# Two expert layers of a one-core hybrid block: routed rows scattered to their tokens and loaded straight, FFN weights split ahead

## The chip, the cores and the metric

The kernel runs on one core of a Trainium2 chip. The metric is the device time in microseconds of one execution. A second time stands beside it, the span of the profiled execution from its first instruction to its last.

## The reference, cut to what matters

Four batches of 512 tokens with 512 features go through causal attention with 16 heads, an expert FFN, latent attention (MLA) with 16 heads, and the same expert FFN again, each with a layer norm in front and a residual sum behind. The FFN is computed as follows.

```python
xf = x.reshape(-1, D)                      # 2048 tokens, D = 512
logits = xf @ gate_w                       # 8 experts
top_logits, top_idx = jax.lax.top_k(logits, 2)
top_gates = jax.nn.softmax(top_logits, axis=-1)
...
h = gelu(jnp.einsum('nd,edh->neh', xf, w1) + b1)      # 256 hidden
out_e = jnp.einsum('neh,ehd->ned', h, w2) + b2
routed = jnp.einsum('ne,ned->nd', gates, out_e)
shared = gelu(xf @ shared_w1 + shared_b1) @ shared_w2 + shared_b2
return (routed + shared).reshape(B, S, D)
```

## The kernel before, in words

Everything is float32 at near full precision: each operand is split into a high part and a low remainder, and each product is three TensorE products (`product`, L72 to L74, high x high, low x high, high x low). The activations `x` stay on chip as 16 tiles of 128 tokens. A **group** is half of them, 8 tiles, two batches.

Attention a (layer 0's, 0 to about 1083 us) loops over head pairs. Beside it, one of 16 pieces of the experts' weights is loaded, split by ACT (L798) and POOL (L806), and stored as `split_w`, and two arrays in DRAM, `sorted_x` and `sorted_y`, are filled with blanks.

An **FFN layer** (`ffn_tensor`, `ffn_scalar`, `ffn_vector`, `ffn_gpsimd`, `ffn_sync`, one instruction stream per engine) has these parts. The shared FFN is cut into two halves of 256 hidden units. The first half is computed ahead of the route, with up products (`up`), GELU (`hidden`), remainder (`rest`), down products (`down`) and the sum into `x` (`add`, L1392). Its weights are split on the way (`split_w1` L1271, `split_w2` on ACT, `rest_w1`, `rest_w2` on POOL). In between, TensorE forms the gate's logits (L1115), ACT takes them out (`logits`, L1299), TensorE turns them (L1123), and DVE picks the two largest (`pick_vector`), places tokens (`place_vector`, positions written at L1017) and writes the tile tables (`tables_vector`). This happens for one group, then for the other.

POOL writes the normalised rows of the eight tiles of a group into `m.stage` (`restage`, L1533), and scatters each tile twice, once per picked expert, to `sorted_x` by indirect DMA (`scatter`, L1541). The second group is restaged into the same buffers once the first group's rows have landed. POOL also issues the loads of the experts' weights (`load_slot`, L1546 to L1549, two slots of 2 MB).

The **route** (`route_tensor`, `route_scalar`, `route_vector`) runs over 39 tiles of 128 sorted rows. In tile i TensorE makes the up product, turns the rows of tile i+2 (L1216), makes the down product of tile i-1 and turns the hidden rows of tile i (L1234). SP loads rows (`load`, L1595) when an earlier tile's turn frees one of two buffers, and stores outputs to `sorted_y` (`store`, L1604). After the route come the second shared half for all four batches and the **combine**: POOL gathers the two outputs of each tile of tokens from `sorted_y` (L1509) through three buffers, DVE adds them with their gate weights (L1498). In layer 0 the latent projections of MLA (five per batch) follow, with the last two batches' combines between them; in layer 1 the result is stored (L1914, L1918).

The order of work is written out by hand in each engine's stream, and counts (semaphores) tie the streams together.

Of the kernel before, what the change touches and what calls it, by code (L numbers as in the profile page):

```python
# [32 lines left out]
B = 4  # L33
# [123 lines left out]
def norm_tile_vector(nc, dve, m, n, r, b, t):  # L157
# [4 lines left out]
    nc.vector.tensor_tensor(m.xT[LO][at], norm_bank(m, r, t)[:, :].rearrange("p (k n) -> p k n", k=KD),  # L162
# [8 lines left out]
def norm_tile_scalar(nc, act, m, n, r, b, t):  # L171
    act.wait_ge(n.turned, NT * (B * r + b) + t + 1)
    nc.scalar.activation(m.xT[HI][:, b, :, t * P:t * P + P],
                         norm_bank(m, r, t)[:, :].rearrange("p (k n) -> p k n", k=KD),
# [3 lines left out]
def norm_tile_tensor(nc, pe, m, n, r, b, t):  # L178
# [4 lines left out]
    for k in range(KD):  # L183
        last = nc.tensor.transpose(norm_bank(m, r, t)[:, k * P:k * P + P],  # L184
                                   m.xn[:, t % 2, k * P:k * P + P], m.ident[:, :])
# [64 lines left out]
def value_weights(m, part):  # L250
# [3 lines left out]
    return m.vw2[HI][:, :], m.vw2[LO][:, :]  # L254
# [198 lines left out]
def attend_scalar(nc, act, m, a, mla, free, first=nothing, mid=nothing, after=nothing, prepare=nothing):  # L453
# [35 lines left out]
    def step(h, odd, b, n1, new=True, mid=None, hook=nothing):  # L489
# [68 lines left out]
        if new and b == 2:  # L558
            prepare(h)
# [125 lines left out]
def attend_gpsimd(nc, pool, m, a, mla, prepare=nothing):  # L685
# [15 lines left out]
    def head(h, odd):  # L701
        if not mla:
# [7 lines left out]
            prepare(h)  # L710
# [39 lines left out]
def attend_sync(nc, sp, m, a, mla, w_dram, wo_dram, wv_dram=None, prepare=nothing):  # L750
# [12 lines left out]
    prepare(0)  # L763
    with sp.Fori(1, H // 2) as pair:
# [3 lines left out]
        prepare(2 * pair - 1)  # L768
        head(2 * pair + 1, 1)
        prepare(2 * pair)  # L770
    prepare(H - 1)


def prepare_sync(sp, m, wr, ws, xs_d, ys_d):
    blank = m.zeros.rearrange("p (r d) -> p r d", r=1).to_broadcast([P, BLOCKS // H, D])
    blanks = [t.rearrange("(p h r) d -> h p r d", p=P, h=H) for t in (xs_d, ys_d)]

    def prepare(j):

        if isinstance(j, int) and j == 0:  # L780
            sp.wait_ge(m.zeros_set, 1)
# [5 lines left out]
        sp.wait_ge(m.prep_lo, j + 1)  # L787
# [14 lines left out]
def prepare_gpsimd(nc, pool, m):  # L802

    def prepare(j):
        pool.wait_ge(m.prep_hi, j + 1)
        nc.gpsimd.tensor_tensor(m.raw_lo, m.raw, m.prep_hi_t.bitcast(F32), ALU.subtract).then_inc(m.prep_lo, 1)  # L806
    return prepare

# [31 lines left out]
def latent_tensor(nc, pe, m, l, f, input_ready, first):  # L840
    for b in range(B):
        input_ready(b)
        for c in range(KQ + 2):
            if b == 0 and c == 0:
                pe.wait_ge(l.w_lo, 1)
            if b == 0 and c == KQ - 1:
                pe.wait_ge(f.y_added, NT * B * SHARED)
            if b == 0 and c == KQ:
                pe.wait_ge(l.w_lo, 2)
# [23 lines left out]
def latent_scalar(nc, act, m, l, f, first, then):  # L873
    act.wait_ge(l.w_loaded, 16)
    act.wait_ge(f.up_done, KH * B * SHARED)
    nc.scalar.activation(m.w[HI][:, :], m.w_raw[:, :], ACT.Copy).then_inc(l.w_hi, 1)
    act.wait_ge(l.wkva_loaded, 16)
    act.wait_ge(f.y_done, NT * B * SHARED)
    nc.scalar.activation(m.wo1[HI][:, 0:768], m.wo_raw[:, 0:768], ACT.Copy).then_inc(l.w_hi, 1)
    for b in range(B):  # L880
# [10 lines left out]
        act.wait_ge(l.tok_done, b + 1)  # L891
        nc.scalar.activation(m.ctok[:, b, :], m.bank[7][:, :], ACT.Copy).then_inc(l.tok_out, 1)
# [5 lines left out]
def latent_vector(nc, dve, m, l, first):  # L898
    def rotary(b):
        dve.wait_ge(l.done, (KQ + 2) * (b + 1))  # L900
        ge(dve, l.rope_added, b)
# [17 lines left out]
def latent_gpsimd(nc, pool, m, l, a, then, gathered, combined):  # L919
    for p, (lo, hi, raw, n) in enumerate(((m.w[LO], m.w[HI], m.w_raw, 1536), (m.wo1[LO], m.wo1[HI], m.wo_raw, 768))):  # L920
        pool.wait_ge(l.w_hi, p + 1)
        nc.gpsimd.tensor_tensor(lo[:, 0:n], raw[:, 0:n], hi[:, 0:n].bitcast(F32), ALU.subtract).then_inc(l.w_lo, 1)
    for b in range(B):
        if b < 2:
            gathered(b)
# [7 lines left out]
        else:  # L933
            pool.wait_ge(l.w_lo, 2)
# [19 lines left out]
READ = 2  # L954
PICKED = 14
# [20 lines left out]

def pick_vector(nc, dve, m, g, L, q):
# [3 lines left out]

    at = slice(q * GT, (q + 1) * GT)

    def first_of_largest(top, pick):
# [3 lines left out]
        then(nc.vector.tensor_reduce(m.rank[:, :], pick, axis=AX.X, op=ALU.max))  # L988
        then(nc.vector.tensor_tensor(pick, pick, wide(m.rank[:, :]), ALU.is_equal))

    dve.wait_ge(g.logits_done, B * L + 2 * q + 2)
    halves = m.bank[4][:, 0:GT * 2 * E].rearrange("p (n e) -> p n e", e=2 * E)
# [3 lines left out]
    first_of_largest(m.top1[:, at], m.pick1)  # L996
    then(nc.vector.scalar_tensor_tensor(out=m.logits, in0=m.pick1, scalar=-FLT_MAX,
                                        in1=m.logits, op0=ALU.mult, op1=ALU.add))
    first_of_largest(m.top2[:, at], m.pick2)
# [35 lines left out]
TABLE = 2 * E + 16 + TILES  # L1035
# [3 lines left out]
def tables_vector(nc, dve, m, rt, L):  # L1039
# [3 lines left out]
    one = slice(0, 1)  # L1043
    total, need, incl, mask, over = m.totals[one, :], m.need[one, 4:4 + E], m.need[one, 12:12 + E], m.mask40, m.sorts
    then(nc.vector.tensor_tensor(total, m.base[one, 1, :], m.table[one, REGION], ALU.subtract))
    steps = m.table[one, STEPS16].rearrange("p (a j) -> p a j", a=1).to_broadcast([1, E, 16])
    wide_total = total.rearrange("p (e a) -> p e a", a=1).to_broadcast([1, E, 16])
    then(nc.vector.tensor_tensor(m.over16[one, :, :], wide_total, steps, ALU.is_gt))
    then(nc.vector.tensor_reduce(need, m.over16[one, :, :], axis=AX.X, op=ALU.add))
    then(nc.vector.tensor_tensor(m.scan[one, 0, 4:4 + E], need, m.need[one, 3:3 + E], ALU.add))  # L1050
    then(nc.vector.tensor_tensor(m.scan[one, 1, 4:4 + E], m.scan[one, 0, 4:4 + E], m.scan[one, 0, 2:2 + E], ALU.add))
    then(nc.vector.tensor_tensor(incl, m.scan[one, 1, 4:4 + E], m.scan[one, 1, 0:E], ALU.add))
    tiles = m.table[one, COUNT].rearrange("p (i a) -> p i a", a=1).to_broadcast([1, TILES, E - 1])
    ends = m.need[one, 12:12 + E - 1].rearrange("p (a e) -> p a e", a=1).to_broadcast([1, TILES, E - 1])
    needs = m.need[one, 4:4 + E - 1].rearrange("p (a e) -> p a e", a=1).to_broadcast([1, TILES, E - 1])
    then(nc.vector.tensor_tensor(mask[one, :, :], ends, tiles, ALU.is_le))
    then(nc.vector.tensor_reduce(over[one, 0, :], mask[one, :, :], axis=AX.X, op=ALU.add))
    then(nc.vector.tensor_tensor(mask[one, :, :], mask[one, :, :], needs, ALU.mult))
    then(nc.vector.tensor_reduce(over[one, 1, :], mask[one, :, :], axis=AX.X, op=ALU.add))
    then(nc.vector.tensor_tensor(over[one, 1, :], m.table[one, COUNT], over[one, 1, :], ALU.subtract))  # L1060
    then(nc.vector.scalar_tensor_tensor(out=over[one, 1, :], in0=over[one, 0, :], scalar=float(CAP // P),
                                        in1=over[one, 1, :], op0=ALU.mult, op1=ALU.add))
    nc.vector.tensor_copy(m.tab[one, E_AT:E_AT + 2 * TILES],
                          over[one, :, :].rearrange("p a n -> p (a n)")).then_inc(rt.tables_out, 1)
    nc.vector.tensor_copy(m.tab[one, END_AT:END_AT + E], incl).then_inc(rt.tables_out, 1)
# [3 lines left out]
TABLES = 12  # L1069


Y_BANK = [2, 5, 6, 7]
W1_PARTS = [slice(0, KD * HF // 2), slice(KD * HF // 2, KD * HF)]


def ffn_tensor(nc, pe, m, n, f, g, rt, L, tail=nothing):
    r, s0 = 2 * L + 1, 2 * B * L
    last_norm = NT * B * (r + 1)

    def up(s, e, b, j):  # L1080
        ge(pe, f.gelu_done, KH * s - KH + j + 1)
        for k in range(KD):
            if b == 0 and j == 0 and k % (KD // 2) == 0:
                pe.wait_ge(f.w1_lo, 2 * (SHARED * L + e) + 1 + k // (KD // 2))
# [5 lines left out]
    def down(u, tiles, ranked=0):  # L1090
        if tiles[0] == 0:
            pe.wait_ge(f.h_lo, KH * (u + 1))
            if u % B == 0:
                pe.wait_ge(f.w2_lo, u // B + 1)
        for t in tiles:
            if t == 3 and ranked:
                pe.wait_ge(g.placed, GROUPS * L + ranked)
            ge(pe, f.y_added, NT * u - NT + t + 1)
            for k in range(KH):
                at = slice(t * P, t * P + P)  # L1100
                last = product(nc, m.bank[Y_BANK[t]][:, :], m.hq[HI][:, u % 2, k, at], m.hq[LO][:, u % 2, k, at],
                               m.wo[HI][:, k, :], m.wo[LO][:, k, :], k == 0, k == KH - 1)
# [1069 lines left out]
```

## Time and profile before

| | |
|---|---|
| median of three runs | 2590.7 us (2590.31 to 2591.72) |
| profiled execution | 2590.89 us, span 2589.1 us, granted TensorE clock 0.962 |
| busy: PE, DVE, ACT, POOL | 2365.8, 1610.0, 1121.3, 685.3 us |
| layer 0: first routed tile's turn, last routed product | 1182.62, 1353.39 |
| layer 0: first MLA product | 1517.02 |
| layer 1: first routed tile's turn, last routed product, span end | 2339.48, 2512.83, 2589.1 |

PE is TensorE, DVE VectorE, ACT ScalarE, POOL GpSimd, SP SyncE, which here issues DMAs alone. Times in the rows are microseconds from the start of the span, where not marked ns. L1541 is line 1541 of the kernel. A name such as `stage<-sorted_x` is what an operation writes and reads.

### The profile page before, as it was taken

To read this page: it belongs to the slowest core of one execution; us is meant where nothing else is said; L and a number is where in the kernel's file an instruction comes from. 1 tells how busy PE (TensorE), PEld (TensorE's weight loads), DVE (VectorE), ACT (ScalarE), POOL (GpSimd) and SP (SyncE) were. 2 spreads that over 40 slices of the span, in tenths; PEclk is the share of its full clock that TensorE was granted. 3 is DMA by queue.
4 is the path that set the end of the run, shared out by engine and by line. 5 is a ranking of instruction groups with operands and counts; after the bars stand their busy time and mean duration, and the time that the engine had idled before them with its cause. 6 is when DMAs were issued, how large, how long until landed. Compare 5 with 4: busy or idle time off the path is not lost.

```text
span 2589.1 us, 41484 instructions
## 1 busy us (share of the span) xinstructions
PE 2365.8 (91%) x13138; PEld 2021.0 (78%) x13138; DVE 1610.0 (62%) x3598; ACT 1121.3 (43%) x2658; POOL 685.3 (26%) x586
## 2 busy tenths in 40 slices
PE   7999999999999999777995789999999999678994
PEld 6888888888888888555774668888888888556774
DVE  7555555555555555752435658888888888743335
ACT  4444444444444444523322246666666666513330
POOL 1101010101010100282003334444444443381014
PEclk9999999999999999888998899999999999888997
DMA  5323232323232322145642100000000000054745
GB/s 180 118 110 119 110 117 109 117 109 117 109 117 109 117 110 98 42 157 191 240 171 94 58 9 18 9 17 9 17 9 17 9 17 17 17 187 165 263 142 179
DMA packets 100051, 254.05 MB, mean 98 GB/s; under 512 B 8864, under 2 KB 8920, under 8 KB 95856
## 3 DMA queue, kind: packets, MB, share of 16 engines
q1 hardware_dynamic: 83568, 181.42, 19.6%
q0 software_dynamic: 16384, 71.35, 7.9%
q8 instruction: 57, 0.93, 0.2%
q14 instruction: 42, 0.34, 0.0%
HBM read 119.01 MB, written 133.73 MB: 98 GB/s over the span
## 4 chain that ended last, share of the span: by engine, by line
PE 80%; DVE 5%; DMA 5%; issue 5%; POOL 3%; ACT 1%; SPq 0%; DVEq 0%; ACTq 0%; POOLq 0%
PE bank L72 24%; PE bank L73 23%; PE bank L74 23%; PE bank L290 5%; DMA stage<-sorted_x 4%; PE bank L1216 2%; DMA stage<-sorted_y,pos 1%; DVE stats L123 1%; POOL sorted_x L1541 1%; DVE x L1498 1%; PE bank L184 1%; POOL stage L1533 1%; PE bank L1228 1%; DVE xn L148 1%; DVE xT_lo L162 1%
## 5 line engine op out<-in xcount | busy, mean ns | idle before, releaser
L590 DVE SCALAR_TENSOR_TENSOR x<-bank,inv,x 128x512 f32<-128x512 f32 x512 | 361.3, 744 | 174.2 <-PE bank L74 172.1
L600 DVE TENSOR_TENSOR hq_lo<-bank,hq_hi 128x512 fp32r<-128x512 f32 (+1 forms) x320 | 201.2, 637 | 270.2 <-ACT hq_hi L539 105.3
L72 PE MATMUL bank<-xT_hi,w_hi 128*128 128x512 f32 x880 | 355.8, 404 | 10.6 <-POOL pt_lo L1947 3.4
L481 ACT ACTIVATE s<-s,top 128x128 f32<-128x128 f32 (+3 forms) x512 | 282.0, 552 | 164.3 <-DVE top L582 164.3
L74 PE MATMUL bank<-xT_hi,w_lo 128*128 128x512 f32 x880 | 349.0, 397 | 0.0
L73 PE MATMUL bank<-xT_lo,w_hi 128*128 128x512 f32 x880 | 348.7, 396 | 0.0
L72 PE MATMUL bank<-wo_hi,hq_hi 128*128 128x512 f32 (+1 forms) x640 | 259.0, 405 | 8.4 <-DVE x L1392 6.7
L73 PE MATMUL bank<-wo_lo,hq_hi 128*128 128x512 f32 (+1 forms) x640 | 253.5, 396 | 0.0
L74 PE MATMUL bank<-wo_hi,hq_lo 128*128 128x512 f32 (+1 forms) x640 | 253.1, 395 | 0.0
L547 ACT ACTIVATE hq_hi<-bank 128x512 fp32r<-128x512 f32 x128 | 76.5, 597 | 390.3 <-PE bank L74 390.3
L582 DVE CUSTOM_DVE_ANT_0 s<-bank,mask 128x128 f32<-128x128 f32 (+3 forms) x512 | 216.7, 479 | 4.3 <-PE bank L74 4.3
L596 DVE TENSOR_TENSOR pt_lo<-bank,pt_hi 128x384 fp32r<-128x384 f32 (+1 forms) x384 | 206.2, 591 | 3.5 <-ACT pt_hi L487 3.4
L72 PEld LDWEIGHTS bank<-xT_hi,w_hi 128*128 128x128 f32 x880 | 168.9, 192 | 47.1 <-issue 5.8
L74 PEld LDWEIGHTS bank<-xT_hi,w_lo 128*128 128x128 f32 x880 | 168.2, 191 | 36.3
L73 PEld LDWEIGHTS bank<-xT_lo,w_hi 128*128 128x128 f32 x880 | 168.8, 192 | 34.7
L487 ACT ACTIVATE pt_hi<-bank 128x384 fp32r<-128x384 f32 (+1 forms) x384 | 174.8, 531 | 40.2 <-PE bank L290 39.7
L806 POOL TENSOR_TENSOR arena<-raw,arena 128x1024 fp32r<-128x1024 f32 x16 | 38.5, 2409 | 546.6 <-ACT arena L798 546.6
L1458 DVE TENSOR_TENSOR hq_lo<-bank,hq_hi 128x512 fp32r<-128x512 f32 x78 | 53.9, 691 | 207.3 <-ACT hq_hi L1348 207.3
L290 PE MATMUL bank<-ident,s 128*128 128x128 f32 x1280 | 163.9, 276 | 18.7 <-ACT s L481 18.7
L290 PEld LDWEIGHTS bank<-ident,s 128*128 128x128 f32 x1280 | 149.5, 142 | 36.8 <-ACT s L481 20.9
L72 PE MATMUL bank<-arena,hq_hi 128*128 x468 | 166.0, 355 | 3.4 <-DVE hq_lo L1463 2.3
L72 PEld LDWEIGHTS bank<-wo_hi,hq_hi 128*128 128x128 f32 x640 | 121.8, 190 | 53.5 <-DVE x L590 17.5
(227 smaller groups left out, 5692.4 us busy)
## 6 DMA issues: line engine op xcount, KB each, us to landing
sorted_x<-rb SPq DMA_DIRECT2D x16, 2304.0 KB, 11.5
sorted_y<-rb SPq DMA_DIRECT2D x16, 2304.0 KB, 16.7
arena<-split_w POOLq DMA_DIRECT2D x16, 2048.0 KB
stage<-sorted_x SPq DMA_DIRECT2D x78, 256.0 KB, 2.7
sorted_y<-stage SPq DMA_DIRECT2D x78, 256.0 KB, 3.1
split_w<-arena SPq DMA_DIRECT2D x32, 512.0 KB, 3.0
w_raw<-dram_wa SPq DMA_DIRECT2D x16, 512.0 KB, 3.7
raw<-dram_wr SPq DMA_DIRECT2D x16, 512.0 KB, 6.2
```

What stands on the lines that cost most here:

```text
L72: nc.tensor.matmul(out, hi, mov_hi, start=first, stop=False)
L73: nc.tensor.matmul(out, hi, mov_lo, start=False, stop=False)
L74: return nc.tensor.matmul(out, lo, mov_hi, start=False, stop=last)
L290: last = nc.tensor.transpose(m.bank[min(j, 2)][:, col:col + P], m.s[:, S_AT[t] + j * P:S_AT[t] + j * P + P], m.ident[:, :])
L481: nc.scalar.activation(at, at, ACT.Exp, bias=m.top[:, b, t:t + 1], scale=-1.0, accum_out=m.rowsum[:, b, t:t + 1]).then_inc(a.probs_ready, 1)
L487: nc.scalar.activation(m.pt_hi[:, dst:dst + n], m.bank[src][:, 0:n], ACT.Copy).then_inc(a.pt_hi, 1)
L547: nc.scalar.activation(m.o[HI][:, :], m.bank[5][:, :], ACT.Copy).then_inc(a.o_hi, 1)
L582: nc.vector.tensor_tensor_reduce(out=m.s[:, S_AT[t]:S_AT[t] + n], in0=out[:, 0:n], in1=m.mask[:, S - n:S], scale=-SCALE, scalar=FLT_MAX, o ...
L590: nc.vector.scalar_tensor_tensor(out=xt, in0=m.bank[6 + t % 2][:, :], scalar=m.inv[:, b, t:t + 1], in1=xt, op0=ALU.mult, op1=ALU.add).then ...
L596: nc.vector.tensor_tensor(m.pt_lo[:, dst:dst + n], m.bank[src][:, 0:n], m.pt_hi[:, dst:dst + n].bitcast(F32), ALU.subtract).then_inc(a.pt_ ...
L600: return nc.vector.tensor_tensor(out, bank, hi.bitcast(F32), ALU.subtract).then_inc(done, 1)
L1458: nc.vector.tensor_tensor(m.xsT[LO][:, i % 2, :], m.bank[T_BANK[i % 2]][:, :], m.xsT[HI][:, i % 2, :].bitcast(F32), ALU.subtract).then_inc ...
```

## The change

The change has several parts, and they touch all five FFN streams.

- **Outputs.** The output of a routed tile is written by POOL's indirect DMA to its tokens' rows of `routed_y` (`scatter_out`); padding rows go to a spare part. The row numbers come from two more columns of each sorted row (token and expert rank, rows of 514 elements; ACT writes them with seven small operations a layer), by two DVE operations of 128x1 per tile (`mark`). The combine reads whole batches that SP loads straight (`load_output`, 2 MB a batch); the gathers are gone.
- **Second group.** DVE writes its normalised rows into a second set of buffers at once, so that POOL restages eight tiles only. There are two `sorted_x`, one per layer, and no `sorted_y`. The fills are made in 24 pieces.
- **Weights.** Shared and latent weights join the experts' as pieces 16 to 23 of the split in attention a (three per head pair), and SP loads both parts. POOL waits at the start for all small loads before anything of attention a.
- **Queues.** Slots are loaded by SP instead of POOL, rows of tiles by ACT instead of SP (the first three by SP), through three buffers.
- **Order.** The shared second half begins before and in the first tile, and its second up product comes before the last tile's down product. Norm, pick and place steps are moved against each other. In layer 0 only batch 0 is combined before the latent projections; batch b+1 is combined, normed and turned inside batch b.

```diff
@@ ffn_tensor, around the route
+    up(B, 0, 0)
+    up(B, 0, 1)
+    down(3, (0, 1, 2, 3))
+    turn(0)
+    turn(1)
+    down(B, (0, 1))
...
+        if i:
+            route_down(i - 1, before)
+        else:
+            down(B, (2, 3))
         turn_hidden(i)
         before = slot
...
+    up(B + 1, 1, 0)
+    up(B + 1, 1, 1)
+    route_down(TILES - 1, before)
@@ ffn_scalar
+    def load(i):
+        act.wait_ge(rt.turned, i0 + i - RING + 1)
+        act.wait_ge(rt.marked, 2 * (i0 + i - RING + 1))
+        block = act.value_load(m.tab[0:1, R_AT + i:R_AT + i + 1], min_val=0, max_val=BLOCKS - 1)
+        load_rows(act, m, rt, xs_d, i, block)
...
+    load(RING)
+    for i in range(TILES):
         gelu(i)
-        if i + 2 < i0 + TILES:
+        if i + 2 < TILES:
             input_hi(i + 2)
...
+        if i + 1 + RING < TILES:
+            load(i + 1 + RING)
...
         hidden_hi(i)
@@ ffn_vector
+    place_vector(nc, dve, m, g, L, 0)
+    norm_start_vector(nc, dve, m, n, r, 3)
+    add(0)
...
+    pick_vector(nc, dve, m, g, L, 1)
+    rest(2, 0)
+    rest(2, 1)
+    place_vector(nc, dve, m, g, L, 1)
...
+            mark(i + 2)
@@ ffn_gpsimd
+        rows = m.stage[i] if i < GT else m.rows[:, i - GT, :]
         for k in range(2):
             nc.gpsimd.indirect_dma_start(xs_d, bass.IndirectOffsetOnAxis(ap=m.pos[:, k, i:i + 1], axis=0),
-                                         m.stage[i % GT], None).then_inc(rt.scattered, 16)
+                                         rows, None).then_inc(rt.scattered, 16)
...
+    def scatter_out(i):
+        pool.wait_ge(rt.marked, 2 * (i0 + i + 1))
+        pool.wait_ge(rt.y_out, i0 + i + 1)
+        nc.gpsimd.indirect_dma_start(ys_d, bass.IndirectOffsetOnAxis(ap=m.ids[:, i % IDS:i % IDS + 1], axis=0),
+                                     m.yb[i % RING], None).then_inc(rt.y_stored[i % RING], 16)
...
+    for i in range(2 * GT):
+        scatter(i)
+    for i in range(TILES):
+        scatter_out(i)
@@ ffn_sync, behind the route
+    for j in range(RING):
+        sp.wait_ge(rt.y_stored[j], 16 * PER_SLOT * (L + 1))
+    for b in range(B - 1):
+        load_output(b)
+    sp.wait_ge(f.up_done, KH * (s0 + 2 * B))
+    after()
+    sp.wait_ge(f.y_done, NT * (s0 + 2 * B))
+    load_output(B - 1)
@@ program, POOL, ahead of attention a
+            pool.wait_ge(small_loaded, SMALL)
+            nc.gpsimd.tensor_copy(m.blank[:, D:ROW], m.table[:, PAD]).then_inc(m.zeros_set, 2)
@@ program, order of the latent batches
-        later = dict(zip([(2, t) for t in range(NT)] + [(3, t) for t in range(NT)],
-                         [(0, 3), (1, 0), (1, 1), (1, 2), (1, 3), (2, 0), (2, 1), (2, 2)]))
+        later = {(b + 1, t): (b, t) for b in range(B - 1) for t in range(NT)}
```

## Rows read from the trace of the kernel before

**Rows 1.** The page's chain that ended last: shares of the span by engine.

```profile
PE 80%; DVE 5%; DMA 5%; issue 5%; POOL 3%; ACT 1%; SPq 0%; DVEq 0%; ACTq 0%; POOLq 0%
```

**Rows 2.** Attention a by stretch: length, busy of PE, PEld, DVE, ACT, POOL, clock, DMA.

```profile
200.00:860.00 660.00, 660.00 (x3869) 586.31 (x3868) 361.63 (x863) 275.91 (x709) 77.52 (x51) 1.00 0.31 114
```

**Rows 3.** Chain in order of time, layer 0 ahead of the route: start, length, what.

```profile
1134.77 0.96 POOL sorted_x L1541
...
1139.74 15.11 POOL stage L1533 x7
...
1157.09 1.06 POOL sorted_x L1541
...
1176.19 2.72 DMA sorted_x<-stage,pos
1179.92 2.61 DMA stage<-sorted_x
1182.62 1.10 PE bank L1216 x4
```

**Rows 4.** The chain between routed tiles of layer 0.

```profile
1200.28 0.59 PE bank L1216 x4
...
1204.22 0.59 PE bank L1216 x4
...
1226.01 0.43 SPq L1595
1226.88 8.11 DMA stage<-sorted_x
```

**Rows 5.** The chain after layer 0's route, through the latent projections.

```profile
1353.16 0.23 PE bank L74
1380.37 0.24 PE bank L74
...
1394.79 1.13 PE bank L184 x4
...
1399.55 0.43 PE bank L72
...
1401.94 0.23 PE bank L72
...
1469.83 2.47 DVE stats L123 x4
...
1475.35 1.09 PE bank L184 x4
...
1482.48 0.47 PE bank L72
...
1499.31 0.47 PE bank L72
...
1517.02 0.50 PE bank L72
```

**Rows 6.** The chain in layer 1: first turn, last routed product, last combine.

```profile
2339.48 1.10 PE bank L1216 x4
...
2512.60 0.23 PE bank L74
...
2585.88 0.75 DVE x L1498
```

**Rows 7.** The page's DMA issues: engine, count, KB each, us to landing.

```profile
x<-dram_x_in SPq DMA_DIRECT2D x3, 1024.0 KB, 10.9
```

**Rows 8.** Timeline of POOL, ACT, DVE: start, length, operation, [idle before, releaser].

```profile
15.22 1.28 POOL L681 TENSOR_TENSOR w_lo<-w_raw,w_hi 128x512 fp32r<-128x512 f32 x1 [10.80 <-ACT w_hi L450]
...
1138.00 0.59 ACT L1299 ACTIVATE w_raw<-bank 16x512 f32<-16x512 f32 x1 [11.57 <-remote]
...
1149.91 0.47 DVE L1017 CAST pos<-posf 128x16 uint32<-128x16 f32 x1
```

**Rows 9.** Waits of layer 1, 2270 to 2300 us: total, times, longest.

```profile
DVE x L1392 <- remote: 8.5, 2, 7.2
```

More of the change, by code:

```diff
@@ L557, in step @@
                                          ACT.Copy).then_inc(a.v_hi, 1)
-        if new and b == 2:
-            prepare(h)
+        if new and not mla:
+            if not odd and b in (1, 2):
+                prepare(h, 0, b - 1)
+            if odd and b == 2:
+                prepare(h, 1, 2)
         hook(b, 3)
@@ L709, in head @@
                 rest_vw(h + 1)
-            prepare(h)
+            for part in (range(2, 3) if odd else range(2)):
+                prepare(h, odd, part)
             return
@@ L870, in latent_tensor, with latent_scalar @@
         first(b, NT - 1)
[L873 to L879, printed above, removed]
+def latent_scalar(nc, act, m, l, rt, first, then):
     for b in range(B):
@@ L954 @@
 READ = 2
+RANKED = 6
 PICKED = 14
@@ L1049, in tables_vector @@
[L1049 to L1065, printed above, removed]
+    total, need, incl, mask, over = m.totals[:, :], m.need[:, 4:4 + E], m.need[:, 12:12 + E], m.mask40, m.sorts
@@ new lines, in tables_vector @@
+    then(nc.vector.tensor_tensor(incl, m.scan[:, 1, 4:4 + E], m.scan[:, 1, 0:E], ALU.add))
+    tiles = m.table[:, COUNT].rearrange("p (i a) -> p i a", a=1).to_broadcast([P, TILES, E - 1])
+    ends = m.need[:, 12:12 + E - 1].rearrange("p (a e) -> p a e", a=1).to_broadcast([P, TILES, E - 1])
+    needs = m.need[:, 4:4 + E - 1].rearrange("p (a e) -> p a e", a=1).to_broadcast([P, TILES, E - 1])
+    then(nc.vector.tensor_tensor(mask, ends, tiles, ALU.is_le))
+    then(nc.vector.tensor_reduce(over[:, 0, :], mask, axis=AX.X, op=ALU.add))
@@ L1247, in down @@
         last.then_inc(rt.y_done, 1)
-    pe.wait_ge(rt.tables_out, 2 * L + 2)
+    ready(1)
+    pe.wait_ge(m.gw_split, 2)
+    pe.wait_ge(m.count_set, COUNT_SET)
+    logits(0)
+    up(0, 0, 0)
+    pe.wait_ge(a.y_added, NT * B * H)
+    turn_logits(0)
+    logits(1)
+    up(0, 0, 1)
+    turn_logits(1)
+    norm_tile(2, 0)
+    up(1, 1, 0)
+    norm_tile(2, 1)
+    norm_tile(2, 2)
+    up(1, 1, 1)
+    norm_tile(2, 3)
+    rank(0)
+    down(0, (0, 1))
+    ready(2)
+    logits(2)
+    down(0, (2, 3), placed=1)
@@ new lines, in ffn_tensor @@
+    turn_logits(2)
+    pe.wait_ge(f.gelu_done, KH * (s0 + 2))
+    norm_tile(3, 0)
+    norm_tile(3, 1)
+    down(1, (0, 1))
+    norm_tile(3, 2)
+    norm_tile(3, 3)
+    down(1, (2, 3))
+    ready(3)
+    logits(3)
+    up(2, 2, 0)
+    turn_logits(3)
+    up(2, 2, 1)
+    up(3, 3, 0)
+    pe.wait_ge(f.y_added, NT * (s0 + 2))
+    rank(1)
+    up(3, 3, 1)
+    down(2, (0, 1, 2, 3), placed=2)
+    up(B, 0, 0)
[4 more added lines that the diff above has]
+    down(B, (0, 1))
@@ L1282, in ffn_scalar, with hidden @@
+    up(B + 3, 3, 1)
+    down(B + 2, (0, 1, 2, 3))
+    down(B + 3, (0, 1, 2, 3))
+    tail(0)
+def ffn_scalar(nc, act, m, n, f, g, rt, a, L, xs_d, root=nothing, tail=nothing):
     r, s0 = 2 * L + 1, 2 * B * L
-    def hidden(s, e, b, j):
+    i0 = TILES * L
+    def hidden(v, j):
+        s, slot = s0 + v, HQ_SLOT[v]
         act.wait_ge(f.up_done, KH * s + j + 1)
         ge(act, f.h_lo, KH * s - KH + j + 1)
-        nc.scalar.activation(m.hid[:, j, :], m.bank[j][:, :], ACT.Gelu, bias=m.bias[:, j:j + 1]).then_inc(f.gelu_done, 1)
+        if v == B + 1 and j == 0:
+            act.wait_ge(rt.h_turned, i0 + TILES)
+        nc.scalar.activation(m.hid[:, j, :], m.bank[j][:, :], ACT.Gelu,
+                             bias=m.b1[:, v // B, j:j + 1]).then_inc(f.gelu_done, 1)
@@ L1375, in route_scalar, with ffn_vector, rest @@
         hidden_hi(i)
-def ffn_vector(nc, dve, m, n, f, g, rt, L, finish, start=nothing, tail=nothing):
-    r, s0 = 2 * L + 1, 2 * B * L
-    def rest(s, b, j):
-        dve.wait_ge(f.h_hi, KH * s + j + 1)
-        nc.vector.tensor_tensor(m.hq[LO][:, b % 2, j, :], m.hid[:, j, :], m.hq[HI][:, b % 2, j, :].bitcast(F32),
+    for v in range(B + 1, 2 * B):
+        hidden(v, 0)
+        hidden(v, 1)
+    root(0)
+    tail(0)
+def ffn_vector(nc, dve, m, n, f, g, rt, a, L, stats=nothing, start=nothing, tail=nothing):
+    r, s0 = 2 * L + 1, 2 * B * L
+    i0 = TILES * L
+    def rest(v, j):
+        slot = HQ_SLOT[v]
+        dve.wait_ge(f.h_hi, KH * (s0 + v) + j + 1)
+        nc.vector.tensor_tensor(m.hq[LO][:, slot, j, :], m.hid[:, j, :], m.hq[HI][:, slot, j, :].bitcast(F32),
@@ L1480, in route_vector @@
+    rest(2, 0)
+    rest(2, 1)
+    place_vector(nc, dve, m, g, L, 1)
+    rest(3, 0)
+    rest(3, 1)
+    add(2)
+    rest(B, 0)
+    rest(B, 1)
+    tables_vector(nc, dve, m, rt, L)
+    add(3)
+    dve.wait_ge(rt.tables_out, TABLES_OUT * (L + 1))
+    input_lo(0)
+    mark(0)
+    input_lo(1)
+    mark(1)
+    add(B, (0, 1))
+    for i in range(TILES):
+        if i + 2 < TILES:
             input_lo(i + 2)
-        if i > i0:
+            mark(i + 2)
+        if i:
             output(i - 1)
-        if i == i0 + 3:
+        else:
+            add(B, (2, 3))
+        if i == 3:
@@ L1484, in route_vector @@
             gate_vector(nc, dve, m, g, L)
         hidden_lo(i)
-    output(i0 + TILES - 1)
+    output(TILES - 1)
+    rest(B + 1, 0)
+    rest(B + 1, 1)
+    rest(B + 2, 0)
+    rest(B + 2, 1)
+    add(B + 1)
+    combine_vector(nc, dve, m, rt, L, 0)
+    rest(B + 3, 0)
+    rest(B + 3, 1)
+    add(B + 2)
+    stats(0)
+    start(0)
+    tail(0)
+    add(B + 3)
 def combine_vector(nc, dve, m, rt, L, b):
+    dve.wait_ge(rt.ys_in[b], YS_LOADS[b] * (L + 1))
     for t in range(NT):
@@ new lines, in ffn_gpsimd, with load_rows, load_split @@
+    for i in range(TILES):
+        scatter_out(i)
+TAGS = 7
+def load_rows(eng, m, rt, xs_d, i, block):
+    rows = xs_d.rearrange("(r p) d -> r p d", p=P)[bass.ds(block, 1), :, :].rearrange("r p d -> p (r d)")
+    eng.dma_start(m.xs[i % RING], rows).then_inc(rt.xs_loaded[i % RING], 16)
+def load_split(sp, ws, piece, at, dst, sem):
+    for part in (HI, LO):
+        src = ws[piece, :, 1024 * part + at.start:1024 * part + at.stop]
+        sp.dma_start(dst[part].bitcast(F32), src).then_inc(sem, 16)
```

858 lines of the change are left out of this document (389 added, 469 removed).

## Prediction

> **What bounds the kernel now.** I read the page's chain first, then the stretches, then the chain in order of time around each place that the diff edits. The chain says TensorE for 80% of the span, DVE and DMA 5% each, POOL 3% [rows 1]. So there are two kernels in one. In the attention stages TensorE never stops: it is busy for all 660 us of a 660 us stretch, while ACT has 276 and POOL 78 [rows 2]. Nothing taken off another engine there buys time, and work added there is free as long as TensorE's feeders stay ahead. The 20% that is not TensorE lies around the two expert layers, and each layer has the same three losses.
>
> (a) *Before the first routed tile.* POOL scatters tokens in two groups of 16 indirect DMAs. The last of group one starts at 1134.77, seven of the eight restages (normalised rows written again into the one stage) fill 1139.74 to 1154.85, group two runs 1157.09 to 1176.19 at 19.1/15 = 1.27 us apiece, its last row lands, the first tile is loaded, and TensorE's turn starts at 1182.62 [rows 3]. TensorE has nothing left for the last 20 us of it.
> (b) *Between the routed tiles.* An undisturbed tile takes 3.94 us (1200.28 to 1204.22) [rows 4]. First turn to last product is 1353.39 - 1182.62 = 170.8 us in layer 0 [rows 3, 5] and 2512.83 - 2339.48 = 173.3 in layer 1 [rows 6]. 39 x 3.94 = 153.7; another 6.6 go to pipeline ends, so about 10.5 and 13 us are stalls. Each stall is a load of one tile's rows that took 7 to 8 us (here 8.11) where an undisturbed one takes 2.61 [rows 3, 4]. There are seven in layer 0, each beside an expert slot's 2 MB of weights.
> (c) *After the tiles.* Combining needs gathers: from the last product to the first MLA product layer 0 needs 1517.02 - 1353.39 = 163.6 us, and layer 1 needs 2589.1 - 2512.83 = 76.3 us to the end of the span [rows 5, 6].
>
> **The change, part by part.** All sums are against the profiled execution, 2590.9 us; the median of the runs is 0.2 lower.
>
> *Attention a.* Eight more weight pieces (24 for 16) each add one ACT and one POOL operation and DMAs on SP; the padded rows lengthen the fills a little. TensorE's cover is complete [rows 2], so 0. If the cover went, ACT, which issues these copies in order with the softmax, would hold TensorE. At the very start POOL gains a wait for all small loads, which stand on SP's queue behind 3 MB of x that take 10.9 us to land; behind that wait are POOL's weight remainders (15.22 now), which TensorE's first product needs [rows 7, 8]. I expect the small loads at about 18, so **+3** (0 to 3).
>
> *Before the route, both layers.* ACT no longer splits shared weights (L1271, twice) in front of its norm copies: about 0.6 each, like the 0.59 of its 512-column copy at L1299 [rows 8], 1.2 us on the path. DVE places group one ahead of the norm start of batch 3 instead of behind it, worth another 2.8 of small operations. So group one starts 4 us earlier. What it frees: 17.2 us of restaging, a 1.9 us wait and 2.2 us of slot issue between the groups, that is 21.4 of the 22.3 from 1134.77 to 1157.09 [rows 3]. What is late next is the placing of group two. That hangs on a thing I can't explain: in the first group's scatter ACT waits 11.57 us at L1299, and DVE some 7 at L1392, for counts of TensorE, although TensorE has done those products; both are let go just after the group's last row lands, 1138.00 against a last start of 1134.77 [rows 3, 8]. Layer 1 shows the same wait, 7.2 us at the longest on DVE [rows 9]. If it comes again, it ends 4 us earlier, at 1134. From there positions took until 1149.91, 11.9 us [rows 8]; about 4 of these are norm and add steps that the new order has done before, so group two starts at 1142, its last at 1142 + 15 x 1.27 = 1161.0, and the turn follows 6.4 later (1182.62 - 1176.19 [rows 3]): 1167.4, **-15.2**. If it does not come again, positions are out at 1135 and the turn is at 1160.4, -22.2. It is in both layers, so I take -15.2 twice. SP now waits for the tables and for the second shared weights before the first tile rows; both are ready while the scatter still runs.
>
> *The route.* Work moves in: the first shared batch's down product and the second batch's up product of the second half. The five such half steps between 1353.39 and 1380.61 take 27.2, so 5.45 each [rows 5]; two of them come before or into the tiles, less 1.5 of end gaps they fill: **+9.4**. (They leave the stage behind.) Stalls: now a tile's rows stand behind a stored tile of the same 256 KB on SP's queue, beside the slot's weights; after, the rows come alone on ACT's queue, the outputs leave by POOL, the slot by SP. The lead is unchanged (issued two tiles ahead, 7.9 us), what goes ahead of the load's end halves, so I put it at 2.61 + (8.11 - 2.61)/2 = 5.4 [rows 3, 4], which is under the lead. Bounds: none of the stalls removed, or all 10.5 and 13. I take **-8 and -10**, most of them, since three writers now meet. The two DVE marks per tile and POOL's scatter (1.27 against 3.94) have room.
> What the trace shows of this is that a load beside a slot's weights took 8.11 where 2.61 is normal [rows 3, 4]. The Trainium skill speaks against the gain ("DMA: Bandwidth & Descriptors", Issuing engines are not separate DMA queues): DMAs from any issuer end on the same 16 engines and interleave, and issuing from several only saves sequencer time. By that rule the stalls stay; it stands as rival B. The same page (Queues, rings and completion order) has each engine take turns between queue rows by packet, and by that the rows alone wait fewer turns.
>
> *After the route, layer 0.* Five half steps are left, 27.3; the combine of batch 0 hides under them; an add, then stats to norm, 1.2 + 5.5 (1469.83 to 1475.35 [rows 5]): 34. Then the latent batches. Before, combines and stats ran partly ahead; now batch b+1 is combined and started inside batch b: serial, 8 x 0.76 = 6.1 for the combine (0.75 a step in [rows 6]), 5.5 for stats and norm, 16.8 for a batch (1482.48 to 1499.31) [rows 5], three times 28.4, then 17.7 for the last (1499.31 to 1517.02). Each of three idle gaps is followed by slow products, 0.43 for 0.23, for some 7 us, half of them lost (1394.79 to 1401.94) [rows 5]: 3 x 3.5. Sum 34 + 85.2 + 17.7 + 10.5 = 147.4, **-16.2**. Bounds: -34 if combines hide under products, -6 if ACT and POOL hops add 3 to each cycle.
>
> *After the route, layer 1.* Eviction, scatter and landing 5, then 2 MB: 3 MB took 10.9 [rows 7], so 7.3; data at +12.3. DVE's adds and combine 0 (18.7 of work) end with TensorE's five half steps, +28.5. Three combines 18.2, last store 2.5 (2585.88 + 0.75 to 2589.1) [rows 6]: 49.2 for 76.3, **-27.1** (-20 if the loads run slower than that).
>
> Sum: 3 + (-15.2 + 9.4 - 8 - 16.2) + (-15.2 + 9.4 - 10 - 27.1) = 3 - 30.0 - 42.9 = -69.9, so 2521.0 profiled, **2520.8** as a median.
>
> **Rivals.**
> A, *TensorE's counts are not held.* Nothing holds them in the second group's scatter, but both first groups show it. 7 us a layer more: 2507.
> B, *contention stays.* Nothing in the bytes is saved, and the scatter's rows join; for it, that three writers meet; against it, that half of what stood ahead is gone from the load's queue. 18 us less gain: 2539.
> C, *slower: ACT pays for issuing.* ACT's load stands between its copy of tile i+2's rows and its copy of tile i's hidden rows, which gates the next down product. It is covered by TensorE's down product of tile i-1, six matmuls of 0.23, 1.4 us. SP issues one in 0.43 [rows 4], POOL's indirect one takes 1.27 [rows 3]: both hide. But no row shows ACT issuing a DMA. If it were held until the one before lands, 0.4 + 2.61 = 3.0, each of 78 tiles grows by 1.6: +125, 2646. It decides (slower than before by 5) from 1.4 + 75/78 = 2.4 us an issue.
> D, *the second group goes no earlier*, because its positions, not the restaging, were the end: then only the 4 us of each layer are won, 22 less: 2543.
>
> **How the numbers follow.** Forecast 0.42, A 0.21, B 0.16, D 0.09, C 0.06, and 0.06 for a gain eaten to nothing or nearly (0.03 within 0.2%, 0.03 between 2560 and 2585). All but C and that 0.03 are faster. About 0.2% is what a measurement of this kernel can tell from no change. Faster 0.91, same 0.03, slower 0.06. The range: low, A's 2507 with all stalls gone (-5.7) and the start free (-3): 2498; high, B's or D's 2539 to 2543 with the latent bound (+10) and the slower tail loads (+7): 2559.
>
> **What would show it.** First turn of layer 0 near 1170 (3 us later for the start) and no POOL restage between two scatter groups; ACT's long wait in the first group there or gone (A); tile period 3.94, row loads under 6 us beside slots; last product to MLA near 147; last product to the end near 49. Wrong it would be if ACT's issue took over 1.4 us, if row loads still took 8, if group two started after 1150, or if TensorE in attention a fell under 100%.

## The result, and the profile after

The changed kernel takes 2586.46 us (median of 20 runs, 2577.68 to 2592.33); the kernel before, beside it, 2592.18 us (median of 20, 2587.52 to 2596.72). The ratio is 0.9978, with an interval of 0.9970 to 0.9987. The forecast was 2520.8, and its range, 2498 to 2559, does not hold the time. The profiled execution of the changed kernel took 2584.21 us, span 2582.6, clock 0.966.

Cut at the same places as in the table ahead of the prediction, in us:

| stretch | before | forecast | after | forecast missed by |
|---|---|---|---|---|
| start to layer 0's first turn | 1182.6 | 1170.4 | 1188.7 | +18.3 |
| layer 0's route | 170.8 | 172.2 | 192.4 | +20.2 |
| last routed product to MLA | 163.6 | 147.4 | 148.3 | +0.9 |
| first MLA product to layer 1's first turn | 822.5 | 807.3 | 816.7 | +9.4 |
| layer 1's route | 173.4 | 172.8 | 187.7 | +14.9 |
| last routed product to the end | 76.3 | 49.2 | 48.7 | -0.5 |

What comes behind the route is as forecast, and 42.9 us are won there. Most of it goes again elsewhere: 6.1 us ahead of layer 0's route, 21.6 and 14.4 inside the two routes. Ahead of layer 1's route 5.8 are won, where 15.2 were forecast. What is left of the span is 6.5 us.

*Ahead of the route.* This is the chain in order of time in layer 0 (start, length, what), where [rows 3] has 1157.09, 1176.19, 2.72, 2.61 and 1182.62.

```profile
1143.61 1.15 POOL sorted_x L1585
...
1162.99 21.88 DMA sorted_x<-rows,pos
1184.95 0.46 SPq L1655
...
1185.88 0.35 SPq L1609
...
1187.02 3.13 DMA stage_pt_hi<-sorted_x
1190.19 1.12 PE bank L1199 x4
```

Group two starts 4.2 us behind the start of group one's last scatter (1139.41), where it was 22.3, and its own last one starts 13.2 us earlier than before, as the change means it to. But its row takes 21.88 us to land, where it took 2.72, and the 13 us are gone (this piece of the chain ends at tile 1's turn; tile 0's is at 1188.74). The waits of TensorE in that stretch, 1140 to 1192 us (total, times, longest), show a second victim of the slow scatter: the second shared weights, 512 KB a load, which SP asks for while the scatter runs.

```profile
PE bank L73 <- DMA w_lo<-split_w: 14.9, 1, 14.9
PE bank L1199 <- DMA stage_pt_hi<-sorted_x: 11.0, 2, 10.7
```

In layer 1 the first of these waits is 17.6 us, and the last scatter's row lands after 18.83.

*In the route.* The chain between tiles of layer 0:

```profile
1236.35 0.31 PE bank L1213
1236.66 0.60 PE bank L1199 x4
1237.34 0.30 ACTq L1360
1237.67 0.15 ACTq L1360
1238.03 9.85 DMA stage_pt_hi<-sorted_x
1247.92 1.11 PE bank L1199 x4
```

ACT issues the load of rows on its own queue now, at 1237.34, and beside a slot's weights the load takes 9.85 us, no less than the 8.11 of [rows 4]. The waits of TensorE from 1190 to 1372 us, layer 0's route without the first turns:

```profile
PE bank L1199 <- DMA stage_pt_hi<-sorted_x: 10.7, 6, 3.0
PE bank L1199 <- DMA stage_vw_lo<-sorted_x: 2.0, 1, 2.0
PE bank L73 <- DVE hq_lo L1465: 1.5, 2, 1.0
```

That is 12.7 us for rows. The same view of the kernel before, 1183 to 1354 us, has 28.8 us, of which 20.4 end at the first turn, so 8.4:

```profile
PE bank L1216 <- DMA stage<-sorted_x: 28.8, 8, 20.4
```

The stalls grew by 4.3 instead of shrinking by 8. And a stall costs more than its wait. This is layer 0's route as a whole, before and after (columns as in [rows 2], the clock third from the end):

```profile
1182.62:1353.39 170.77, 160.56 (x976) 135.40 (x977) 66.99 (x120) 57.74 (x124) 17.10 (x27) 0.97 0.57 200
1188.74:1381.17 192.43, 177.41 (x1024) 147.97 (x1025) 83.17 (x202) 58.59 (x124) 36.39 (x38) 0.94 0.57 195
```

The granted clock falls from 0.97 to 0.94. By the trace's record of it, TensorE runs 21.2 us of this route at 1.2 GHz, its lower level, where it was 10.8 us. Most of the 21.2 us lies right at five of the stalls, which are 1.6 to 3.0 us long. At half of 2.4 GHz, 10.4 us more cost about 5.2 us, an estimate from these figures. In layer 1 it is 13.7 us for 14.4.

*Behind the route.* The chain's ends in layer 0 (last routed product, first MLA product) and in layer 1 (last routed product, last combine); [rows 5, 6] have 1353.16, 1517.02, 2512.60 and 2585.88.

```profile
1380.94 0.23 PE bank L75
...
1529.47 0.50 PE bank L73
...
2533.71 0.23 PE bank L75
...
2579.24 0.75 DVE x L1557
```

*The start.* TensorE's first product stands at 21.00 us, where it was at 16.64, for it waits for POOL's remainder of the first weights. The waits of the first 60 us say so:

```profile
PE bank L73 <- POOL w_lo L697: 6.9, 1, 6.9
```

The rest of attention a adds 2.5 us net. TensorE has no gap there (same columns as [rows 2]):

```profile
200.00:860.00 660.00, 660.00 (x3854) 583.14 (x3853) 359.04 (x859) 278.80 (x709) 89.75 (x56) 1.00 0.37 129
```

### The profile page after: what moved, and what is told of

Its sections match the earlier page's. It is cut to its first block, busy times and chain, and to the rows that moved or that the text cites. A ratio compares the mean times of both kernels' runs of the same rounds, so it can differ in the third digit from the quotient of the medians.

```text
span 2582.6 us, 41564 instructions
## 1 busy us (share of the span) xinstructions
PE 2382.4 (92%) x13138; PEld 2024.4 (78%) x13138; DVE 1627.7 (63%) x3756; ACT 1115.7 (43%) x2658; POOL 621.8 (24%) x520
## 4 chain that ended last, share of the span: by engine, by line
PE 83%; DMA 6%; DVE 6%; POOL 2%; ACT 1%; issue 1%; SPq 1%; ACTq 0%; DVEq 0%; POOLq 0%
PE bank L73 25%; PE bank L74 24%; PE bank L75 24%; PE bank L303 5%; DMA stage_pt_hi<-sorted_x 4%; DMA sorted_x<-rows,pos 2%; PE bank L1199 2%; DVE x L1557 1%; POOL sorted_x L1585 1%; DVE stats L136 1%; DMA stage_vw_lo<-sorted_x 1%; PE bank L197 1%; DVE xT_lo L175 1%; PE bank L1213 1%; PE bank L1170 1%
## 5 line engine op out<-in xcount | busy, mean ns | idle before, releaser
L73 PE MATMUL bank<-xT_hi,w_hi 128*128 128x512 f32 x880 | 364.8, 415 | 70.1 <-DMA w_lo<-split_w 32.6
L74 PE MATMUL bank<-xT_lo,w_hi 128*128 128x512 f32 x880 | 358.9, 408 | 0.0
L73 PE MATMUL bank<-wo_hi,hq_hi 128*128 128x512 f32 (+1 forms) x576 | 232.4, 403 | 0.7 <-DVE xT_lo L175 0.7
L74 PE MATMUL bank<-wo_lo,hq_hi 128*128 128x512 f32 (+1 forms) x576 | 228.5, 397 | 0.0
L75 PE MATMUL bank<-wo_hi,hq_lo 128*128 128x512 f32 (+1 forms) x576 | 227.4, 395 | 0.0
L835 POOL TENSOR_TENSOR arena<-raw,arena 128x1024 fp32r<-128x1024 f32 x24 | 58.0, 2417 | 529.9 <-ACT arena L823 529.9
L303 PE MATMUL bank<-ident,s 128*128 128x128 f32 x1280 | 164.1, 276 | 17.7 <-ACT s L494 17.7
L73 PEld LDWEIGHTS bank<-wo_hi,hq_hi 128*128 128x128 f32 x576 | 109.3, 190 | 42.5 <-DVE x L606 15.4
L739 POOL TENSOR_TENSOR qf<-ra,rb 64x512 f32<-64x512 f32 x64 | 82.7, 1292 | 246.3 <-DVE rb L870 244.2
L697 POOL TENSOR_TENSOR w_lo<-w_raw,w_hi 128x512 fp32r<-128x512 f32 (+1 forms) x64 | 67.3, 1054 | 258.5 <-ACT w_hi L463 256.2
```

The source lines that it names most:

```text
L73: nc.tensor.matmul(out, hi, mov_hi, start=first, stop=False)
L74: nc.tensor.matmul(out, hi, mov_lo, start=False, stop=False)
L75: return nc.tensor.matmul(out, lo, mov_hi, start=False, stop=last)
L303: last = nc.tensor.transpose(m.bank[min(j, 2)][:, col:col + P], m.s[:, S_AT[t] + j * P:S_AT[t] + j * P + P], m.ident[:, :])
L739: nc.gpsimd.tensor_tensor(m.qf[HALF:P, :], m.ra[HALF:P, :], m.rb[HALF:P, :], ALU.add).then_inc(a.rope_added, 1)
```

## The experiments

The kernel before took 2592.17 us beside the runs with rows of 528 and 544, the earlier loads and the first of the combined kernels, and 2590.49 us beside the other four (medians of 7 runs each). One theory was that the scatter and the row loads share one trouble, many packets in queues at the same engines. The rival was that the scatter's own writes had become dear, through the row's length of 514 elements (2056 B) in place of 512, and that the row loads are another matter.

### The row's length: 528, 544 and 520 elements

The changed kernel with longer rows; the added columns are blanks, and the tiles that hold such rows are widened to match.

```diff
-ROW = D + 2
+ROW = D + 16
```

(`D + 32` in the second kernel, `D + 8` in the third.)

> The changed kernel with sorted rows of 528 elements (2112 B, a multiple of 64 B) for 514 (2056 B); the 14 added columns are blanks, set by eight small operations a layer. Theory L (row length): the scatter is slow because of the 2056 B rows. Then its packets take about 170 to 190 ns a row pair as in the kernel before (168), for 425 in the changed kernel, the last of group two lands 3 us after its issue instead of 21.9, the second shared weights land about 10 us earlier, and the first turn of layer 0 comes some 19 us earlier (1188.7 to about 1170), layer 1's some 10 to 15 us earlier: 2550 to 2560 us. Theory Q (queueing): it is slow because both groups now lie in flight at once, with no pause for a restage; then the row length changes nothing, packets stay near 400 ns and the time near 2584.

> The same with rows of 544 elements (2176 B, a multiple of 128 B). Theory L with a border at 64 B: same as with 528, packets longer by 3%, time within 3 us. Theory L with a border at 128 B or more: 528 stays slow and this one is fast. Theory Q: packets near 400 ns again.

> The changed kernel with sorted rows of 520 elements (2080 B, a multiple of 32 B, not of 64 B). If the border that matters is 32 B, packets are as fast as with 528 (172 ns) and the time is about 2545. If it is 64 B, they stay near 400 ns and the time stays near 2575 to 2585.

With 528 elements: 2544.41 us (2538.92 to 2546.68, 4 runs), ratio to the kernel before 0.9811 (0.9794 to 0.9827). With 544: 2546.63, with 520: 2546.71 (one run each). The chain ahead of layer 0's route with 528:

```profile
1162.14 2.74 DMA sorted_x<-rows,pos
1164.95 0.46 SPq L1659
...
1165.90 0.35 SPq L1613
...
1167.04 3.06 DMA stage_pt_hi<-sorted_x
1170.14 1.12 PE bank L1200 x4
```

The last scatter starts within 1 us of where it did, and its row lands in 2.74. The first turn is at 1168.56, 20.2 earlier than with 514; in layer 1 the stretch ahead of the first turn is 16.6 shorter. The span falls by 37.5, so this is nearly all of it. The time is 6 us below what theory L expected, whose two shares, 19 and 10 to 15 us, were too small. The DMA view of the stretch around the scatters shows why (queue: packets, MB, share of 16 engines; then issues: count, KB, median us to landing). The changed kernel, 1119 to 1186 us:

```profile
q0 software_dynamic: 2560, 8.42, 82.5%
...
w_lo<-split_w SPq DMA_DIRECT2D x1, 512.0 KB, 19.9
...
sorted_x<-rows,pos POOLq DMA_INDIRECT x16, 17.7
```

With 528, 1118 to 1169 us:

```profile
q0 software_dynamic: 2560, 8.65, 43.7%
...
w_lo<-split_w SPq DMA_DIRECT2D x1, 512.0 KB, 6.3
sorted_x<-rows,pos POOLq DMA_INDIRECT x16, 3.1
```

The same 2560 packets took 0.825 x 67 x 16 = 884 us of engine time for 8.42 MB, 105 us a MB; with 528 they took 0.437 x 51 x 16 = 357 us for 8.65 MB, 41 us a MB. With 520, again 1118 to 1169 us, it is 42:

```profile
q0 software_dynamic: 2560, 8.52, 43.6%
```

So more bytes in the same number of packets cost 2.5 times less, and nothing about queues or issuers differs. The theory of crowded queues falls for the scatter. How a dearer byte becomes a late landing can be worked out: one scatter's 128 rows are 0.263 MB, which at 105 us a MB take 16 engines 1.73 us, and POOL issues a scatter every 1.27 us. So they pile up, and in the trace the landings grow from 5.67 us for the first of layer 0's 32 scatters to 21.88 for the last. With 528 elements it is 0.70 us a scatter, and they land within 2.7 to 6.3 us.

Of the lengths tried, 2056 B alone is slow. It is no multiple of 32; 2048, 2080, 2112 and 2176 are, and all of them are fast (with 544 elements the same view gives 40 us a MB; for 2048 B the first expectation has the kernel before, 168 ns a packet). That reading fits all five but was not tested at another odd length, nor whether it is the row's start on chip or in DRAM that counts, as the edit moves both. The Trainium skill ("DMA: Bandwidth & Descriptors", How a descriptor splits into AXI transactions) has a descriptor that does not start at a multiple of 256 B pay for bytes ahead of its start. That points towards the row's length, but by that rule rows of 2080 and 2112 B would pay as well, and here they do not. Loads of such rows, moreover, are no dearer: 3.13 us with 2056 B and 3.06 with 2112, in the two chains above. The measurement decides: what suffers is the scatter's writing, and at 2056 B.

### Row loads issued one tile earlier

The changed kernel, rows still of 514 elements; the turn that frees the buffer, tile i+2's, has been made by then.

```diff
+    load(RING + 1)
     for i in range(TILES):
...
-        if i + 1 + RING < TILES:
-            load(i + 1 + RING)
...
         hidden_hi(i)
+        if i + 2 + RING < TILES:
+            load(i + 2 + RING)
```

> The changed kernel with ACT's row loads issued a tile earlier (rows of tile i+5 behind the hidden copy of tile i, for i+4 behind the row copy). Theory T (lead): the stalls beside an expert slot's weights come from a load of 7 to 10 us against a lead of 6.9, so a lead of about 9.5 leaves under 3 us of some 13 per layer: about 18 us less, 2566. Theory B (contention takes the bandwidth): the load waits as much longer as it is issued earlier, the stalls stay within 3 us and so does the time.

2568.3 us (one run). Layer 0's route falls from 192.4 to 175.9, layer 1's from 187.7 to 179.1. The waits of TensorE in layer 0's route:

```profile
PE bank L73 <- DMA b<-sum_b: 3.1, 2, 2.5
PE bank L73 <- DVE hq_lo L1466: 1.3, 2, 1.1
...
PE bank L1199 <- DMA stage_pt_hi<-sorted_x: 0.4, 1, 0.4
```

The 12.7 us of waiting for rows is 0.4. The time at 1.2 GHz in this route is 5.2 us, where it was 21.2, and that is worth about another 8. The first load beside each slot still takes 6.7 to 8.8 us (7.6 to 9.9 with the change alone), but it is covered. What is late next is the slot itself (its last part, `b`), for 3.1. The stretches ahead of the two first turns are 4.7 and 4.3 longer than with the change alone, the last scatter's row landing after 27.76 and 25.01 us, though nothing ahead of the routes was edited: the price of 2056 B is not the same in the two profiles.

### DVE's low part of the hidden rows ahead of the output

On rows of 528. In the changed kernel DVE works like this in a tile that takes 4.3 us (timeline: start, length, operation, [idle before, releaser]):

```profile
1258.47 0.69 DVE L1450 TENSOR_TENSOR w_lo<-bank,xs_turned 128x512 fp32r<-128x512 f32 x1 [1.18 <-ACT xs_turned L1355]
1259.08 0.20 DVE L1456 TENSOR_SCALAR first<-stage_pt_hi,esc 128x1 f32<-128x1 f32 x1
1259.32 0.22 DVE L1459 SCALAR_TENSOR_TENSOR ids<-first,stage_pt_hi,table 128x1 uint32<-128x1 f32 x1
1260.71 0.69 DVE L1473 TENSOR_TENSOR stage_pt_lo<-bank,b 128x512 f32<-128x512 f32 x1 [1.17 <-issue]
1261.32 0.41 DVE L1465 TENSOR_TENSOR hq_lo<-bank,hq_hi 128x256 fp32r<-128x256 f32 x1
```

`hq_lo`, which the next down product needs, stands behind the two marks and the output (`stage_pt_lo`). About nine tiles a layer take some 4.3 us in place of 3.94. The edit:

```diff
-        if i:
-            output(i - 1)
-        else:
+        if not i:
             add(B, (2, 3))
...
         hidden_lo(i)
+        if i:
+            output(i - 1)
```

> Rows of 528 and only the order on DVE changed (low part of the hidden rows ahead of the output eviction). If the tiles of 4.3 us come from DVE's longer chain (two marks, then the eviction, then the low part), these tiles fall to 3.94 and the route is some 3 us a layer shorter than with 528 alone (171.1 and 170.4 from the first hidden turn to the last): 2538. If they come from the row loads, nothing changes: 2544.

2554.22 us (one run), 10 slower than rows of 528 alone. `hq_lo` does come ahead of the output now:

```profile
1242.20 0.42 DVE L1466 TENSOR_TENSOR hq_lo<-bank,hq_hi 128x256 fp32r<-128x256 f32 x1 [0.33 <-ACT hq_hi L1372]
1243.63 0.69 DVE L1474 TENSOR_TENSOR stage_pt_lo<-bank,b 128x512 f32<-128x512 f32 x1 [1.01 <-issue]
```

and the 4.3 us tiles take 3.92 to 3.98. But the routes grew from 189.7 and 190.0 to 194.2 and 196.3. The waits for rows of layer 0, 1160 to 1360 us (7.1 of them at the first turn):

```profile
PE bank L1200 <- DMA stage_pt_hi<-sorted_x: 21.5, 7, 7.1
PE bank L1200 <- DMA stage_vw_lo<-sorted_x: 2.3, 1, 2.3
```

That is 16.7 in the route, where rows of 528 alone have 12.2. A faster tile gives the load less lead (about 6.5 us from the load's start to the turn that needs it, for 6.7), and the loads beside slots were slower too, 8.5 to 10.4 us. The longer stalls cost clock as well: TensorE runs 26.9 and 29.9 us of the two routes at 1.2 GHz, where it was 18.2 and 17.0. The expectation missed in its sum: the step is worth something only where the loads have their lead, as in the next kernel.

### All three together, and the small loads ahead of x

The first kernel has rows of 528, the earlier loads and DVE's order. The second adds this on SP's queue at the start:

```diff
-            for b in range(1, B):
-                load_x(b)
             sp.dma_start(m.gw_raw[:, :, :], gate).then_inc(small_loaded, 16)
...
             sp.dma_start(m.b2both, b2s).then_inc(small_loaded, 16)
+            for b in range(1, B):
+                load_x(b)
```

> Rows of 528, loads a tile earlier, and DVE's low part of the hidden rows ahead of the output eviction of the tile before. If L and T hold and add, and the order on DVE takes the 0.37 us out of the nine tiles per layer in which the down product waits for it (3 us a layer): 2585 - 28 - 18 - 6 = about 2533. If only L holds: about 2553. If neither: 2580.

> Rows of 528, early loads, low part first, and at the start SP issues the small loads ahead of x's batches 1 to 3. If POOL's wait for the small loads is what moved the first product from 16.6 to 21 or 22, it returns to about 17 and the time falls by 4 to 5 us against the same kernel without this (2521.7): 2517. If x's batch 1 is then late, its projection waits and the gain is given back: 2521.

The first: 2521.69 us (2518.38 to 2523.63, 4 runs), ratio 0.9730 (0.9713 to 0.9746), routes of 174.0 and 181.6. That is 11 us below the expectation, which had put the rows at 28 us where they alone took 37.5 from the span. The second: 2517.03 us (2514.74 to 2522.9, 4 runs), ratio 0.9716 (0.9694 to 0.9737), span 2513.6. The intervals of the two overlap; what the trace shows is that the first product is at 17.2 us, and its wait is that of the kernel before again:

```profile
PE bank L73 <- POOL w_lo L698: 2.7, 1, 2.7
```

In its layer 0 route, 1163 to 1338 us, 0.6 us is left of the wait for rows (7.1 are the first turn's), and 2.6 for a slot:

```profile
PE bank L1200 <- DMA stage_pt_hi<-sorted_x: 7.5, 2, 7.1
PE bank L73 <- DMA b<-sum_b: 2.6, 1, 2.6
...
PE bank L1200 <- DMA stage_vw_lo<-sorted_x: 0.2, 1, 0.2
```

In layer 1 the slots are later; the first of the two kernels waits 8.3 us for them there, and its second route is 7.6 longer than its first. This last version is faster than both the kernel before and the changed one.

### The kernel before, with slot 0's load behind the restaging

This looks for what held TensorE's counts in the kernel before [rows 8]. Of the 11.57 us of ACT's wait there, 4.4 are its product's own time: the product ends at 1130.86, ACT starts at 1138.00, so the count is held for some 7.1.

```diff
-    load_slot(0)
     for i in range(GT):
         scatter(i)
     for i in range(GT, 2 * GT):
         restage(i)
+    load_slot(0)
     load_slot(1)
```

> The kernel before, with the load of expert slot 0 behind the first group's scatter and the second restage instead of ahead of them. If the 11.6 us in which ACT waits for TensorE's count in that scatter come from the slot's 2 MB on POOL's queue, ACT's wait falls to its product's own 5 us and TensorE's gap of 5 us ahead of L1123 goes. If they come from the scatter itself, both stay. The time changes by under 3 us either way, as POOL sets the first turn: 2590 to 2593.

2595.68 us (one run), against 2590.49. Under 3 us of difference were expected; the 5.2 lie within the 2589.80 to 2597.93 of the kernel before, so no change of time is shown. ACT's wait at L1299 shrinks from 11.57 to 4.5 us (waits of ACT, 1115 to 1165 us):

```profile
ACT w_raw L1299 <- PE bank L1115: 5.0, 2, 4.5
```

ACT starts 0.04 us behind the product's end now. In layer 1 the same wait shrinks from 11.6 to 4.5. So the hold comes with the slot's 2 MB on POOL's queue ahead of the first scatter. In the changed kernel that slot goes by SP, and the hold does not come again: the waits of ACT for the logits of layer 0's second group are 3.5 and 3.9 us. The first turn, 1183.20, is where it was: with restaging and slot between the groups, the hold was not what set it. How a transfer keeps a count from ACT and DVE is open.

## Why the prediction was wrong, step by step

**The step that failed most: "the padded rows lengthen the fills a little".** The two added columns were put at next to nothing, as if they cost their bytes alone (257 KB a tile for 256), and for the scatter at nothing at all. They made rows of 2056 B, and the scatter's writes 2.5 times dearer. The prediction took the last landing and the step to the first turn over unchanged (6.4 us) from [rows 3]; the landing alone took 21.88. The rows of 528, 544 and 520 settle it: with 528, 20.2 us in layer 0 and 16.6 in layer 1.

**"Pre-route -15.2": the wrong rival of two.** With the dear writes taken away, the first turn is where rival A put it, without a hold. Rows of 528 gain 20.3 in layer 0 (the 14.1 from 1182.62 to 1168.56, and the 6.2 that the start and attention a took back ahead of it) and 22.3 in layer 1, for A's 22.2. The hold was taken over into the sum because its cause was not known; it came with slot 0's load on POOL's queue, which the change moves to SP.

**"What goes ahead of the load's end halves", 5.4 us and -8, -10.** A load beside a slot takes 7.6 to 9.9 us on its own queue. Rival B was right in this: the Trainium skill's rule ("DMA: Bandwidth & Descriptors", Issuing engines are not separate DMA queues) has transfers of all issuers interleave on the same engines, and this trace agrees, with 9.85 us against 8.11. The other rule that the prediction drew from that page, turns taken by packet, did not shorten the load. In the load shown, which starts at 1238.03, the first packet of rows starts 3.9 us later, while the slot's 256 packets of 8192 B run from 1237.98 to 1245.14, at 376 ns each. The six loads that stall layer 0's route take 8.8 us on average, where those of the kernel before take 7.7; with rows of 528 it is 8.6, so the row's length is not the reason, and no run took it apart further. The lead, put at 7.9 us, was in fact 6.9 (from the load's start to the turn that needs it; 6.4 in the kernel before). One tile more of lead removed 16.5 and 8.6 us from the two routes, in a kernel where the loads themselves were about 1 us quicker. Behind the route the prediction had counted slow products after each gap; for the stalls inside it no such term was in the sum.

**"The two DVE marks have room": partly wrong.** They and the output stand ahead of `hq_lo`, and about nine tiles a layer take some 0.37 more, 3.3 us. With the half steps that the route took over (+9.4 by the forecast) and the 4.3 of stalls, 17.0 of layer 0's 21.6 are named; in layer 1 the same terms, with stalls of 12.7 for 9.5, give 15.9 for a measured 14.4. The clock accounts for most of the rest in layer 0: with the 5.2 us above it is 22.2 for 21.6, and in layer 1, where TensorE has 0.7 us less at 1.2 GHz, 15.6 for 14.4. What is left over was not taken apart.

**"+3" at the start, and "0" in attention a.** The start took 4.4; SP's queue behind x was the right place, as the version with the small loads first shows. The other 2.5 are net: a drift of 3.9 us builds up over attention a, with TensorE busy all the time, and some of it comes back at its end. The drift is 3.9 and 3.8 in the kernels with rows of 514, 1.3 to 1.5 in the four with 528, 1.9 with 520 and 3.3 with 544, one profile each. It goes with the row's length, and so perhaps with the fills, but not in its order; no run took it apart, and its cause is open.

**What held.** Behind the route, 147.4 and 49.2 were forecast, 148.3 and 48.7 measured: straight loads for gathers, and the serial combine, norm and batch, go about as worked out. In layer 0 the three serial rounds take 33.8, 30.8 and 30.8 us, for 28.4 and 3.5 of slow products; in layer 1 DVE is done with combine 0 and its adds at +28.4 for +28.5, and three combines take 17.7 for 18.2. Rival C, ACT paying for issuing, did not come: an issue is 0.30 and 0.15 us of ACT's queue in the chain above. Nor did D: group two's last scatter started at 1162.99, or 1156.1 without the 6.9 that the start and attention a cost, between the forecast's 1161.0 and the 1154.0 that it would be without a hold. Group one's first scatter, forecast 4 us earlier, is 2.1 earlier by the same reckoning (1119.99 for 1115.24).

## What to carry to other kernels

When a row that is scattered to DRAM gets a column more, look at its length in bytes first: here two floats more made the writes 2.5 times dearer, and a few blank columns on top gave it back. A load that is late beside a large transfer wants lead, here an issue one tile earlier into a buffer that is already free, not a queue of its own. A stall of TensorE is to be counted with the slow products behind it. And before a tile is made faster, look at which loads live on its length.

## What was not expected of the hardware

- The engine time of a scatter went from 105 to 42 us a MB between rows of 2056 B and rows of 2080 B, while a load of 2056 B rows took 3.13 us, and one of 2112 B rows 3.06.
- The slow scatter takes others along: 512 KB of weights took 19.9 us to land beside it, and 6.3 beside the fast one.
- A count of TensorE reached ACT some 7.1 us after the product's end beside a 2 MB load on POOL's queue and a scatter behind it, and 0.04 us after it with the load moved behind the scatter.
